# A six-layer transformer decoder on eight cores: experts tile by tile, a rotary bias as a column, and a router gate taken from the raw sum

## Chip, cores and metric

The kernel runs on 8 cores of one Trainium2 chip. Each core has its own 4 of the 32 batches and a copy of all weights; the cores don't talk to each other. The metric is device microseconds of the slowest core. TensorE is called PE below, VectorE DVE, ScalarE ACT, GpSimd POOL, and SP is the engine that issues most of the DMAs.

## What is computed

The input x is [32, 64, 128], all in fp32. Six sublayers follow one another, each as `x = layernorm(x + f(x))`; the reference, cut to what matters:

```python
# A: linear attention, 16 heads of 8: phi(q) (phi(k)^T v) / (phi(q) . sum phi(k)), phi = elu + 1
# B: cross attention on a context, causal, 16 heads, with biases
# C: weights = softmax(x @ gate_w + gate_b); the best 2 of 4 routed experts by weight,
#    shared = (relu(x @ sw1 + sb1) @ sw2 + sb2).sum / 2 over two shared experts
#    routed = sum of weight * (relu(x @ rw1 + rb1) @ rw2 + rb2)        (F = 512)
# D: causal self attention; q, k = x @ W.T + b, then rope: Y * cos + turned(Y) * sin
# E: cross attention with roles turned: keys and values from the context, a relative
#    position bias and a key mask
# F: probs = softmax(x @ Wr.T) over 8; y = (gelu(x @ W1[7] + b1[7]) @ W2[7] + b2[7]) * probs[7]
```

## The kernel before

A core has 256 tokens, held as two tiles t of 128 tokens. The engines' programs are written out by hand, each engine's instructions in a fixed order, and they meet through semaphores. An engine that waits holds all that stands behind it in its program. PE's passes for fp32 are two for each matmul.

**Start.** SP (L273 to L294) issues the loads in order: x transposed, the rows of biases, the second part of pack A (`wq_lin`, `bq_lin`, `block_mask`, `half_mask`, `ident`, 409 columns), the context, pack B, masks, the experts' weights, pack C, and so on. ACT's queue issues the first part of pack A. PE projects keys and values, waits for `s_pa` (all of pack A) and projects the queries (L328), then makes the state products (L337), which wait for phi_k of a tile from DVE (L882); DVE masks the states with `block_mask` (L896).

**Attentions B, D, E** (`attention_body` on each engine, L479, L795, L1010). For each tile and half of the heads: scores in PSUM (L418), a row maximum (L987) and a subtraction (L1001) on DVE, exponentials on ACT (L753), PE turns the probabilities (L432), ACT copies them (L772), PE multiplies with the values (L459); then DVE divides the heads, PE turns them, ACT copies, PE projects them out (L470), and DVE normalizes tile by tile (`collect`, `variance`, `normalize`), with the deviation from ACT's logarithm and exponential (L726, L728) or from POOL's power (L1189). `turn_x` and `take_xT` turn the normalized rows for the next layer. Between these, `keep_busy` (L305) issues bf16 matmuls of 512 columns on zeros whose result nobody reads.

**Experts C.** 24 hidden blocks of 128 features (`hidden`, L559, both tiles at once in 256 columns; `hidden_half`, L550, one tile) go through one of three PSUM banks and ACT's relu (`activate`, L792) into a ring of six, and from there into the output matmuls (L575). Blocks 0 to 3 are done as halves, tile 0's ahead of tile 1's (`first_tile`, `feed_forward`); the other 20 for both tiles; the last six outputs are those of tile 0 and then of tile 1. DVE makes the gate of four in ten small steps (`gate_step`) and adds the experts' outputs by their weights (L1094).

**Into D.** PE first writes the bias of the keys and queries into the four PSUM areas (`open_rotated`, L400), then adds the projections (`project_rotated`, L383). DVE multiplies by cos and sin (L975) and adds both halves (`rope_sum`, L982); ACT and POOL mask the keys by head (L745, L1231). POOL then adds a bias to the rows (L1216) and masks the keys of layer E in one instruction of 2048 elements (L1222).

**F and the end.** `gate(1, t)` gives tile t's eight logits from the normalized turned rows; DVE takes the maximum and subtracts it (`router_shift`), POOL takes e to that power (L1206), DVE sums, inverts and multiplies (`router_weight`), and the last sum (L1129) scales tile t's outputs by the gate. Two normalizations and two output DMAs end the kernel.

## Time and profile before

| | |
|---|---|
| median of 3 runs | 91.07 us (90.71 to 91.18) |
| the profiled execution | 90.18 us, span 88.0 us |
| PE, busy | 79.5 us, 90% of the span |
| PE weight loads, busy | 58.8 us, 67% |
| DVE, busy | 52.9 us, 60% |
| ACT, busy | 47.8 us, 54% |
| POOL, busy | 23.7 us, 27% |
| HBM read | 6.50 MB |

Times of rows are microseconds from the start of the span. In the chain of work each line is a piece of time and who held it. In the timeline the columns are the start, the time from start to end, engine, line, operation, what is written from what, the count of instructions, and in brackets the idle time before with what ended it. PE's instructions overlap, so that distances between starts say more than their lengths.

### The profile page before, as it was taken

The numbers are of one execution on the slowest core, as the hardware profiler recorded it, in microseconds if no ns is written. First come the engines' busy times: TensorE is split into PE (matmuls) and PEld (weight loads), VectorE is DVE, ScalarE is ACT, GpSimd is POOL, SyncE is SP. The second block draws the span as 40 slices with busy tenths as digits, with TensorE's granted clock in tenths as the row PEclk, the third lists the DMA queues.
The fourth block names the chain that finished last, engine by engine and source line by source line (L and its number), as shares of the span: only waits on it lengthen the run. The fifth ranks groups of instructions, "written<-read, shape, count | busy, mean of one in ns | idle before, by whom it ended". The sixth has DMA issues, their size and how long they took to land.

```text
span 88.0 us, 1860 instructions; the slowest of 8 cores (87.2 to 88.0 us)
## 1 busy us (share of the span) xinstructions
PE 79.5 (90%) x692; PEld 58.8 (67%) x692; DVE 52.9 (60%) x162; ACT 47.8 (54%) x122; POOL 23.7 (27%) x32
## 2 busy tenths in 40 slices
PE   6999996999989999999999998999989899999900
PEld 2595463347959899999999985347852278778700
DVE  0205899798734049952102758697765998742870
ACT  4115076479345655646464226969754488554850
POOL 7401156000002695000000025995000000227810
PEclk9999999999999999999999999999999999999999
DMA  1789899999995000000000000000000000000002
GB/s 13 129 220 257 229 281 272 300 346 331 255 134 205 2 0 0 4 0 0 7 0 0 0 0 0 0 0 7 0 0 0 0 0 7 0 0 0 0 0 60
DMA packets 3049, 6.73 MB, mean 77 GB/s; under 512 B 353, under 2 KB 1633, under 8 KB 3042
## 3 DMA queue, kind: packets, MB, share of 16 engines
q1 hardware_dynamic: 2754, 6.44, 27.4%
q10 hardware_dynamic: 288, 0.20, 0.7%
q8 instruction: 5, 0.08, 0.4%
q14 instruction: 2, 0.02, 0.0%
HBM read 6.50 MB, written 0.13 MB: 75 GB/s over the span
## 4 chain that ended last, share of the span: by engine, by line
PE 76%; DVE 11%; ACT 5%; issue 2%; POOL 2%; ACTq 0%; POOLq 0%
PE ps_s L559 10%; PE ps_m L459 7%; PE ps_s L575 6%; PE ps_s L418 5%; PE ps_s L305 4%; PE ps_t L432 4%; PE ps_m L575 4%; PE ps_s L550 3%; PE ps_t L575 3%; DVE row_max L987 3%; PE ps_m L470 3%; PE ps_m L305 2%; POOL g_exp L1206 2%; DVE heads L931 2%; DVE shifted L1001 2%
## 5 line engine op out<-in xcount | busy, mean ns | idle before, releaser
L792 ACT ACTIVATE shifted<-ps_s,pc 128x256 f32<-128x256 f32 (+1 forms) x36 | 14.5, 426 | 11.4 <-PE ps_s L559 7.6
L1189 POOL TENSOR_TENSOR rstd<-var_eps,minus_half 128x1 f32<-128x1 f32 x7 | 4.1, 584 | 48.5 <-DVE var_eps L944 48.5
L559 PE MATMUL ps_s<-xT,w_ff 128*128 128x256 f32 x40 | 11.9, 380 | 0.0
L987 DVE TENSOR_REDUCE row_max<-ps_s 128x16 f32<-128x1024 f32 x6 | 7.3, 1220 | 1.8 <-PE ps_s L418 1.7
L575 PE MATMUL ps_s<-w_ff,shifted 128*128 128x128 f32 x48 | 8.0, 280 | 0.0
L1001 DVE TENSOR_TENSOR shifted<-ps_s,row_max 128x512 f32<-128x512 f32 x12 | 7.7, 685 | 0.2
L575 PEld LDWEIGHTS ps_s<-w_ff,shifted 128*128 128x128 f32 x48 | 7.4, 191 | 0.6
L753 ACT ACTIVATE probs<-shifted 128x512 f32<-128x512 f32 x9 | 5.5, 631 | 2.4 <-DVE shifted L1001 2.3
L559 PEld LDWEIGHTS ps_s<-xT,w_ff 128*128 128x128 f32 x40 | 6.1, 192 | 0.0
L432 PE MATMUL ps_t<-pa,probs 128*128 128x128 f32 x36 | 5.7, 281 | 0.2
L432 PEld LDWEIGHTS ps_t<-pa,probs 128*128 128x128 f32 x36 | 4.0, 140 | 2.3 <-ACT probs L753 1.9
L550 PE MATMUL ps_s<-xT,w_ff 128*128 128x128 f32 x32 | 5.4, 291 | 0.1
L418 PE MATMUL ps_s<-k_heads_B,qT 64*64 64x512 f32 x32 | 4.8, 610 | 0.7 <-ACT qT L737 0.4
L1240 POOL TENSOR_TENSOR rel_keys<-rel,key_neg 128x1024 f32<-128x1024 f32 x2 | 4.7, 2358 | 1.7 <-DMA rel<-in_rel_table 1.7
L575 PEld LDWEIGHTS ps_m<-w_ff,shifted 128*128 128x128 f32 x32 | 4.8, 191 | 0.4
L575 PE MATMUL ps_m<-w_ff,shifted 128*128 128x128 f32 x32 | 4.9, 274 | 0.0
L305 PE MATMUL ps_s<-nothing 128*128 128x512 bf16 x10 | 4.0, 554 | 0.9 <-POOL nothing L1244 0.9
L550 PEld LDWEIGHTS ps_s<-xT,w_ff 128*128 128x128 f32 x32 | 4.2, 191 | 0.6 <-ACT shifted L792 0.4
L575 PE MATMUL ps_t<-w_ff,shifted 128*128 128x128 f32 x32 | 4.5, 280 | 0.1
L575 PEld LDWEIGHTS ps_t<-w_ff,shifted 128*128 128x128 f32 x32 | 4.1, 191 | 0.3 <-ACT shifted L792 0.3
L1094 DVE SCALAR_TENSOR_TENSOR y_C<-ps_m,g_weights,y_C 128x128 f32<-128x128 f32 x4 | 1.2, 347 | 4.5 <-PE ps_m L575 4.5
L772 ACT COPY probsT<-ps_t 128x512 f32<-128x512 f32 x6 | 3.5, 587 | 0.7 <-PE ps_t L432 0.4
(185 smaller groups left out, 165.3 us busy)
## 6 DMA issues: line engine op xcount, KB each, us to landing
w_ff<-in_w_experts SPq DMA_DIRECT2D x7, 512.0 KB, 12.9
pc<-in_pack_c SPq DMA_DIRECT2D x1, 605.0 KB, 10.8
rel<-in_rel_table SPq DMA_DIRECT2D x2, 256.0 KB, 17.1
b<-in_b_rows SPq DMA_DIRECT2D x1, 448.0 KB, 17.3
pb<-in_pack_b SPq DMA_DIRECT2D x1, 289.5 KB, 5.4
pa<-in_pack_a SPq DMA_DIRECT2D x1, 204.5 KB, 4.9
pb<-in_pack_b SPq DMA_DIRECT2D x1, 128.5 KB, 4.8
xT<-in_xT SPq DMA_DIRECT2D x1, 128.0 KB, 3.0
```

The source lines that it names most:

```text
L305: pe.matmul(bank_[:], nothing[:].broadcast_to([P, P]), nothing[:].broadcast_to([P, 512]), start=True, stop=True)
L418: mm = pe.matmul(ps_s[t][half][batch(b), :], q[rows_, batch(b)], k_heads[lay.name][rows_, t * BT + b, :, :], start=False, stop=True, skip_ ...
L432: mm = pe.transpose(ps_t[half][:, i * P:(i + 1) * P], probs[:, t, first:first + 2, :], ident)
L459: mm = pe.matmul(ps_m[t][batch(b), i * 2 * HV:(i + 1) * 2 * HV], probsT[:, t, i, batch(b)], v_heads[lay.name][:, t * BT + b, i, :], start= ...
L550: pe.matmul(h_bank[j % 3][:, tok(t)], w1(expert(f, 0), j), xT[:, 1 + 3 * f, tok(t)], start=True, stop=True).then_inc(s_mm1, 1)
L559: pe.matmul(h_bank[j % 3][:, 0:N], w1(e, j % FB), xT[:, 1 + 3 * f, :], start=True, stop=True)\
L575: pe.matmul(acc_bank[group][t][:, t * D:(t + 1) * D], h[:, (f * C_BLOCKS + j) % RING, tok(t)], w2(e, j % FB), start=first and t == 0 and g ...
L753: act.activation(probs[:, t, some, :], shifted[:, t, some, :], ACT.Exp, scale=HD**-0.5 if lay is not LAYER_E else 1.0).then_inc(s_exp, 1)
L792: act.activation(h[:, k % RING, some], h_bank[j % 3][:, some], ACT.Relu if f == 0 else ACT.Gelu, bias=W("C_b1" if f == 0 else "F_b1")[:, j ...
L987: dve.tensor_reduce(row_max[:, t, :], ps_s_tile[t][:].rearrange("p (h k) -> p h k", k=S), AX.X, ALU.max)\
L1001: dve.tensor_tensor(shifted[:, t, some, :], ps_s[t][half][:].rearrange("p (h k) -> p h k", k=S), row_max[:, t, some].unsqueeze(2).broadcas ...
L1240: pool.tensor_tensor(rel_keys[:, t, :, :], rel[:], key_neg[:, t, :].unsqueeze(1).broadcast_to([P, H, S]), ALU.add)\
```

## The change

At the start, `wq_lin` and `bq_lin` become a DMA of their own with a semaphore of their own, ahead of the rest of pack A. In the attentions, 15 of the `keep_busy` matmuls, at 11 places, go. In layer B, DVE normalizes tile 0 before it divides tile 1's heads, and tile 0's rows are turned before tile 1's heads. In the experts, blocks 0 to 7 (both shared experts) run as halves, all of tile 0 ahead of tile 1, blocks 8 to 19 for both tiles, and blocks 20 to 23 (the last routed expert) again as halves, tile 0 first; tile 1's output projection of layer B stands behind the second half block, ACT takes tile 0's deviation between tile 1's last activations, and DVE adds the shared experts ahead of the gate's steps. In D, the first key area of tile 0 gets no bias matmul: its projection starts the sum and DVE adds the bias as a column in two steps; the order of the areas, the projections and the rotary sums changes, the last query sum stands behind tile 0's maximum, and POOL waits for the query sums before layer E's keys. In F, the router's weights are centred over the features (`centre_gate`), tile 1's sum ahead of normalization is also made in turned form (`turned_sum`), and its logits come from those two (`gate_raw`), with the deviation multiplied in behind. The diff, cut:

```diff
-HALF_BLOCKS = 4
+APART = 2 * F // P
...
+TOGETHER = C_BLOCKS - FB
+STEPS_C = C_BLOCKS + APART + FB
...
+FIRST_A, SECOND_A = PACK_A["wkv_lin"].stop, PACK_A["bq_lin"].stop
...
-            sp.dma_start(pa[:, FIRST_A:], pack_a[:, FIRST_A:]).then_inc(s_pa, 16)
+            sp.dma_start(pa[:, FIRST_A:SECOND_A], pack_a[:, FIRST_A:SECOND_A]).then_inc(s_pa_q, 16)
+            sp.dma_start(pa[:, SECOND_A:], pack_a[:, SECOND_A:]).then_inc(s_pa, 16)
...
-                pe.wait_ge(s_pa, 16)
+                pe.wait_ge(s_pa_q, 16)
...
+                biased = (t, i) == (0, 0)
+                if biased:
...
+                    pe.wait_ge(s_sum_C[T - 1], SHARED_SUM + 2)
                 for kind in range(2):
                     mm = pe.matmul(rotated[t][i][:, kind * P:(kind + 1) * P], W("D_w" + TURNED[i][kind]),
-                                   xT[:, LAYER_D.norm, tok(t)], start=False, stop=True, skip_group_check=True)
+                                   xT[:, LAYER_D.norm, tok(t)], start=biased and kind == 0, stop=True, skip_group_check=True)
...
+                if i == 0:
+                    pe.wait_ge(s_sum_C[T - 1], SHARED_SUM + 1)
+                elif t == 0:
+                    pe.wait_ge(s_h, STEPS_C)
+                else:
+                    pe.wait_ge(s_sum_C[T - 1], SHARED_SUM + 3)
...
-                if lay is not LAYER_E:
-                    keep_busy(ps_m[0], 2 if lay is LAYER_B else 3)
                 turn_probs(lay, 0, 0)
-                keep_busy(ps_m[1], 1)
                 turn_probs(lay, 0, 1)
-                keep_busy(ps_m[1], 1)
                 attend(lay, 0, 0)
...
                               start=True, stop=True).then_inc(s_marked, 1)
-                    keep_busy(ps_t[0], 1)
+                    centre_gate()
+                elif lay is LAYER_B:
+                    turn_x(1, 0)
                 else:
-                    keep_busy(ps_t[0], 2 if lay is LAYER_B else 1)
-                if lay is LAYER_E:
...
+                if lay is LAYER_B:
+                    first_tile_C()
+                    return
+                if lay is LAYER_E:
+                    open_turned_sum()
...
-                    if lay is LAYER_E:
-                        gate(1, 0)
-                    first_tile(0 if lay is LAYER_B else 1)
-                    if lay is LAYER_E:
-                        gate(1, 1)
+                    turned_sum()
+                    gate(1, 0)
+                    first_tile_F()
...
+            def centre_gate():
+                pe.wait_ge(s_minus_mean, 1)
+                pe.matmul(ps_t[0][:, 0:NR], ident, W("F_gate"), start=True, stop=False)
+                pe.matmul(ps_t[0][:, 0:NR], minus_mean[:], W("F_gate"), start=False, stop=True)\
+                    .then_inc(s_centred_mm, 1)
...
+            def open_turned_sum():
+                pe.matmul(ps_s[1][1][:, 0:P], ident, xT[:, LAYER_E.norm, tok(1)], start=True, stop=False)
...
+            def turned_sum():
+                pe.matmul(ps_s[1][1][:, 0:P], W("E_wo"), headsT[:, 1, :], start=False, stop=True)\
+                    .then_inc(s_turned_sum_mm, 1)
...
+            def gate_raw():
+                pe.wait_ge(s_turned_sum, 1)
+                pe.matmul(logits_F[1], turned_y[:], gate_centred[:], start=True, stop=True).then_inc(s_gate_mm, 1)
...
+            def first_tile_C():
+                for j in range(APART):
+                    if j >= LAG:
+                        output(0, j - LAG, 0)
+                    hidden_half(0, j, 0)
+                    if j == 1:
+                        project_out(LAYER_B, 1)
+                    if j == 5:
+                        gate(0, 0)
+                turn_x(1, 1)
+                for j in range(APART - LAG, APART):
+                    output(0, j, 0)
...
+            def feed_forward_C():
+                for j in range(APART):
+                    if j >= LAG:
+                        output(0, j - LAG, 1)
+                    hidden_half(0, j, 1)
+                    if j == 2:
+                        gate(0, 1)
+                for j in range(APART, TOGETHER):
+                    hidden(j)
+                    for t in range(T):
+                        if t or j - LAG >= APART:
+                            output(0, j - LAG, t)
+                for j in range(TOGETHER, TOGETHER + LAG):
+                    hidden_half(0, j, 0)
                     for t in range(T):
                         output(0, j - LAG, t)
-                for t in range(T):
-                    for j in range(C_BLOCKS - LAG, C_BLOCKS):
-                        output(0, j, t)
+                hidden_half(0, C_BLOCKS - 1, 0)
+                for j in range(TOGETHER, C_BLOCKS):
+                    output(0, j, 0)
+                for j in range(TOGETHER, C_BLOCKS):
+                    hidden_half(0, j, 1)
+                    if j == C_BLOCKS - 2:
+                        output(0, TOGETHER, 1)
+                for j in range(TOGETHER + 1, C_BLOCKS):
+                    output(0, j, 1)
...
+            def first_tile_F():
+                for j in range(3):
+                    hidden_half(1, j, 0)
+                    if j == 1:
+                        gate_raw()
+                output(1, 0, 0)
+                hidden_half(1, 3, 0)
+                turn_x(4, 1)
+                open_last(1)
+                for j in range(1, F_BLOCKS):
+                    output(1, j, 0)
...
-            feed_forward(0)
-            pe.wait_ge(s_h, C_BLOCKS)
-            pe.wait_ge(s_sum_C[T - 1], SHARED_SUM + 3)
-            open_rotated(0, 0)
+            feed_forward_C()
+            turn_x(2, 0)
             open_rotated(0, 1)
+            project_rotated(0, 0)
+            project_rotated(0, 1)
             open_rotated(1, 0)
-            turn_x(2, 0)
+            turn_x(2, 1)
             open_rotated(1, 1)
-            project_rotated(0, 0)
-            turn_x(2, 1)
-            project_rotated(0, 1)
...
+            def take_centred():
+                act.wait_ge(s_centred_mm, 1)
+                act.copy(gate_centred[:], ps_t[0][:, 0:NR]).then_inc(s_centred, 1)
...
+            def take_turned_sum():
+                act.wait_ge(s_turned_sum_mm, 1)
+                act.copy(turned_y[:], ps_s[1][1][:, 0:P]).then_inc(s_turned_sum, 1)
...
-                take_headsT(lay, 1)
-                take_xT(lay.norm + 1, 0)
+                if lay is LAYER_B:
+                    take_xT(1, 0)
+                    take_headsT(lay, 1)
+                else:
+                    if following:
+                        take_centred()
+                    take_headsT(lay, 1)
+                    take_xT(lay.norm + 1, 0)
                 if following:
                     seed(1, 1)
                     take_q(following, 0)
+                    deviation(lay.norm + 1, 1)
                 else:
+                    if lay is LAYER_E:
+                        take_turned_sum()
                     act.wait_ge(s_pc, 16)
-                    for j in range(3):
+                    for j in range(APART if lay is LAYER_B else F_BLOCKS):
                         activate(lay is LAYER_E, j, t=0)
-                if following:
-                    deviation(lay.norm + 1, 1)
-                if not following:
-                    activate(lay is LAYER_E, 3, t=0)
...
+            def feed_forward_C():
+                for j in range(APART):
+                    activate(0, j, t=1)
+                take_gate()
+                for j in range(APART, TOGETHER):
+                    activate(0, j)
+                for t in range(T):
+                    for j in range(TOGETHER, C_BLOCKS):
+                        if t and j == TOGETHER + 2:
+                            deviation(2, 0)
+                        activate(0, j, t=t)
...
+                if (t, i) == (0, 0):
+                    for kind, table in enumerate(("cos", "sin")):
+                        last = dve.scalar_tensor_tensor(
+                            rotating[:, t, i, kind, :].rearrange("p (b s) -> p b s", b=BT),
+                            rotated[t][i][:, kind * P:(kind + 1) * P].rearrange("p (b s) -> p b s", b=BT),
+                            W("D_bk_columns")[:, kind:kind + 1], W(table).unsqueeze(1).broadcast_to([P, BT, S]),
+                            ALU.add, ALU.mult)
+                    last.then_inc(s_rope_mul, 1)
+                    return
...
+                    if lay is LAYER_D and t == 0:
+                        rope_sum(1, 1)
...
-                divide_heads(1, lay)
-                normalize(n, 0, y_sum[0])
+                if lay is LAYER_B:
+                    normalize(n, 0, y_sum[0])
+                    divide_heads(1, lay)
+                else:
+                    divide_heads(1, lay)
+                    normalize(n, 0, y_sum[0])
...
+                    router_maximum(0)
                     router_shift(0)
+                    router_maximum(1)
                 normalize(n, 1, y_sum[1])
+                if lay is LAYER_E:
+                    router_shift(1)
...
+                if t:
+                    dve.wait_ge(s_rstd_power, BY_POWER.index((4, 1)) + 1)
+                    dve.tensor_scalar(g_shifted[:, t, :], logits_F[t], g_max[:, t:t + 1], rstd[:, t, :], ALU.subtract,
+                                      ALU.mult).then_inc(s_gate, 1)
...
+                shared_bias()
+                for t in range(T):
+                    start_sum_C(t)
+                dve.wait_ge(s_mm2[T - 1], SHARED)
+                for t in range(T):
+                    add_sum_C(t, 1, acc_bank[0][t][:, t * D:(t + 1) * D], 1.0 / NS)
...
                             collect(2, t, y_C[:, t, :])
+                            variance(2, t)
                             if t == 0:
-                                variance(2, 0)
-                normalize(2, 0, y_C[:, 0, :])
-                variance(2, 1)
+                                normalize(2, 0, y_C[:, 0, :])
+                rope_products(0, 0)
+                rope_sum(0, 0)
                 normalize(2, 1, y_C[:, 1, :])
...
-            rope_products(0, 0)
-            rope_sum(0, 0)
             rope_products(0, 1)
+            rope_sum(0, 1)
             rope_products(1, 0)
+            rope_sum(1, 0)
             rope_products(1, 1)
-            rope_sum(0, 1)
-            rope_sum(1, 1)
-            rope_sum(1, 0)
...
+            pool.memset(minus_mean[:], -1.0 / D).then_inc(s_minus_mean, 1)
...
+            pool.wait_ge(s_rope_q, T)
             mask_keys("E", slice(0, HH))
```

## Rows read from the trace of the kernel before

**Rows 1.** The page, parts 2 and 4: granted clock by slice, chain by engine and line.

```profile
PEclk9999999999999999999999999999999999999999
...
PE 76%; DVE 11%; ACT 5%; issue 2%; POOL 2%; ACTq 0%; POOLq 0%
...
PE ps_s L559 10%; PE ps_m L459 7%; PE ps_s L575 6%; PE ps_s L418 5%; PE ps_s L305 4%; PE ps_t L432 4%; PE ps_m L575 4%; PE ps_s L550 3%; PE ps_t L575 3%; DVE row_max L987 3%; PE ps_m L470 3%; PE ps_m L305 2%; POOL g_exp L1206 2%; DVE heads L931 2%; DVE shifted L1001 2%
```

**Rows 2.** Chain in order of time, the start (start us, us, what).

```profile
1.96 5.10 DMA pa<-in_pack_a
...
7.11 0.70 PE ps_m L328 x2
```

**Rows 3.** Timeline of the start (start, duration, engine, line, operation, idle before).

```profile
2.36 0.43 SPq L277 DMA_DIRECT2D ctxT<-in_ctxT  x1
...
5.65 0.61 PE L324 MATMUL ps_s<-pa,xT 128*128 128x128 f32 x4
...
6.64 0.48 DVE L882 SCALAR_TENSOR_TENSOR phi_k<-exp_k,relu_k 128x128 f32<-128x128 f32 x2
...
7.74 0.52 PE L337 MATMUL ps_s<-v_ones,phi_k 64*128 64x144 f32 x4
```

**Rows 4.** Timeline of layer D's value products; busy times 86 to 87 by window.

```profile
59.92 1.08 PEld L459 LDWEIGHTS ps_m<-v_heads_D,probsT 128*64 128x64 f32 x32 [0.32 <-ACT probsT L772]
...
86.00:87.00 1.00, 0.00 (x0) 0.00 (x0) 0.04 (x1) 0.00 (x0) 0.00 (x0) 0.59 0.28 78
```

**Rows 5.** Chain in order of time, expert layer and layer D's first scores.

```profile
26.40 0.74 PE ps_s L550 x6
...
31.10 0.43 PE ps_s L559 x2
...
47.56 1.78 PE ps_t L575 x16
...
54.52 1.19 PE ps_s L418 x8
```

**Rows 6.** Timeline from the expert layer's end to layer D's first subtraction.

```profile
49.70 0.29 ACT L726 ACTIVATE log_var<-mean_var,eps 128x1 f32<-128x1 f32 x1 [1.63 <-DVE mean_var L940]
...
50.26 0.35 DVE L951 TENSOR_SCALAR x_new<-y_C,mean_var,rstd 128x128 f32<-128x128 f32 x1
...
51.56 0.35 DVE L951 TENSOR_SCALAR x_new<-y_C,mean_var,rstd 128x128 f32<-128x128 f32 x1 [0.67 <-POOL rstd L1189]
...
52.88 1.28 ACT L745 ACTIVATE k_heads_D<-qkT,pa 128x128 f32<-128x128 f32 x4 [0.29 <-DVE qkT L982]
...
53.19 0.61 PE L383 MATMUL ps_s<-xT,pc 128*128 128x128 f32 x4
...
57.00 1.29 DVE L1001 TENSOR_TENSOR shifted<-ps_s,row_max 128x512 f32<-128x512 f32 x2
```

**Rows 7.** Timeline: GpSimd's masks and one small DVE step beside one.

```profile
28.58 4.66 POOL L1240 TENSOR_TENSOR rel_keys<-rel,key_neg 128x1024 f32<-128x1024 f32 x2 [0.78 <-DMA rel<-in_rel_table]
...
32.57 0.69 DVE L1048 TENSOR_TENSOR g_probs<-g_exp,g_inv 128x8 f32<-128x8 f32 x1
...
57.13 3.63 POOL L1222 TENSOR_TENSOR k_heads_B<-kT_E,pa 128x2048 f32<-128x2048 f32 x1
```

**Rows 8.** Chain in order of time, the end.

```profile
80.57 0.28 ACT xT L732
...
81.82 1.66 POOL g_exp L1206
...
84.14 0.36 DVE y_F L1129
```

**Rows 9.** Timeline of the end.

```profile
79.31 1.65 POOL L1206 TENSOR_TENSOR g_exp<-base_e,g_shifted 128x8 f32<-128x8 f32 x1
...
81.63 1.32 ACT L792 ACTIVATE shifted<-ps_s,pc 128x128 f32<-128x128 f32 x4 [0.80 <-PE ps_s L550]
...
82.38 1.11 PE L575 MATMUL ps_t<-w_ff,shifted 128*128 128x128 f32 x8
```

More of the change, by code:

```diff
@@ new lines, in feed_forward_C, with feed_forward_F @@
+                for j in range(TOGETHER + 1, C_BLOCKS):
[11 more added lines that the diff above has]
+                    output(1, j, 0)
+            def feed_forward_F():
+                for j in range(F_BLOCKS):
+                    hidden_half(1, j, 1)
+                for j in range(F_BLOCKS):
+                    output(1, j, 1)
@@ L852, in _ @@
             attention_body(LAYER_B)
-            feed_forward(0)
-            deviation(2, 0)
+            feed_forward_C()
             take_xT(2, 0)
@@ L1097, in feed_forward_C @@
             def feed_forward_C():
-                for step in range(2, GATE_STEPS):
-                    gate_step(step)
                 shared_bias()
@@ L1102, in feed_forward_C @@
                     start_sum_C(t)
+                dve.wait_ge(s_mm2[T - 1], SHARED)
+                for t in range(T):
+                    add_sum_C(t, 1, acc_bank[0][t][:, t * D:(t + 1) * D], 1.0 / NS)
+                for step in range(2, GATE_STEPS):
+                    gate_step(step)
                 dve.wait_ge(s_gate, GATE_STEPS)
@@ L1320, in arrays @@
         part[f"D_b{n}_turned"] = part[f"D_b{n}"][:, turned]
+    part["D_bk_columns"] = column(np.concatenate([part["D_bk"], part["D_bk_turned"]], 1))
     for layer in "BDE":
```

109 lines of the change are left out of this document (44 added, 65 removed).

## Prediction

> **What bounds the kernel now.** I read the page's chain of work first, then the chain in order of time, then timelines of the places where the chain leaves TensorE (PE). The chain lies on PE for 76% of the span, and PE's granted clock is full in every slice [rows 1]. So either PE's passes have to become fewer, which this change hardly does, or the places where PE waits have to shrink. The reader is to see three such places. At the start the chain sits in the DMA of pack A's second part until 7.06, and the query projection L328 follows it [rows 2]. Around the expert layer, PE works tile by tile with waits at the front, and at the back both tiles' last outputs come together, after which normalization, rotation and key masking follow one another until the scores of layer D at 54.52 [rows 5, 6]. At the end, tile 1's last gate goes through a transposition, a copy, a matmul, two VectorE (DVE) steps and GpSimd's power before the final sum at 84.14 [rows 8].
>
> **Start.** PE finishes issuing the key and value projections near 6.1 [rows 3] and then waits for all of pack A, though L328 needs only 129 of its 409 remaining columns. The change sends those as a transfer of their own. The state products behind L328 also need phi_k of tile 0, which is the first of two DVE steps in 0.48 us from 6.64 [rows 3]: ready near 6.9. They start at 7.74 now [rows 3]. So the gain is at most 0.8, and any landing of the small transfer before 6.5 gives all of it. The trace has no transfer of this size here; between landing at once (PE free at 6.1) and landing with the whole at 7.06, I take the early side, since a third of the bytes is nearest to that. The rest of pack A is issued one issue later, 0.43 [rows 3], thus lands up to 7.5, and the block mask in it is first used by DVE after the state products, at 7.6: covered by a hair. If the cover is gone, every further 0.1 us of lateness costs 0.1. All later transfers also move up to 0.43 back; context and pack B are wanted only after 9. **Take -0.75, ends 0 and -0.8.**
>
> **Filler matmuls taken out of the attentions.** They run while PE would wait anyway: the value products start when ScalarE (ACT) has copied the turned probabilities, not when the filler ends [rows 4]. All 11 such places are alike: **0**, if the clock stays up.
>
> **Experts, front.** From 26.40 to the first block of both tiles at 31.10, PE does 8 half hidden blocks and 5 outputs (26 passes), two gates and one transposition [rows 5]. A pass of 128 columns costs 1.78/16 = 0.111 [rows 5], the gates 0.34 each and the transposition 0.14 by their share of that chain, in all 3.7 of the 4.7 us; about 1.0 is waiting. Splitting blocks costs nothing: two halves are 0.444 against 0.43 for a block of 256 columns [rows 5]. With eight blocks of tile 0 ahead of tile 1, the waiting for tile 1's rows is covered. DVE now normalizes tile 0 before it divides tile 1's heads, which makes tile 1's output projection some 0.5 late; its rows are then wanted after 18 half blocks or outputs, 0.7 us of reserve. Without that cover it would cost the 0.5. So PE would finish at 48.4 instead of 49.34.
>
> **Experts, back.** Now tile 0's last output is six passes before the end, 48.67. After the change 16 passes of tile 1 follow it, and it ends at 48.4 - 1.78 = 46.6. But ACT takes tile 0's deviation ahead of tile 1's last two activations. From 46.6, DVE sums, takes statistics and aggregates (1.0 in the present order, 48.67 to the logarithm at 49.70 [rows 6]), ACT needs 0.5 (49.70 to 50.2, x_new of tile 0 following at 50.26 [rows 6]), then two activations of 0.32 [rows 9], then two outputs: PE ends at about 49.2. Of the 1.0 won, 0.1 is left for tile 1; tile 0's normalized rows are ready at 48.7 instead of 50.6, but their transposition stands behind tile 1's last output in PE's order.
>
> **Rotary part.** Transposition of tile 0 at 49.2 instead of 50.67; copy and projection, 50.4. DVE's two new products with the bias as a column cost between 0.42 (one step of 256 columns now, which the trace has in the same form) and 0.7 (two steps of 0.35, as long as a 128-column step with a scalar [rows 6]); I take 0.7, the nearer form. With the rotary sum it ends at 51.5, and only then does DVE normalize tile 1: 51.5 against 51.56 [rows 6]. So tile 1 gains nothing, and what is late next is PE's order: tile 1's transposition and copy end at 52.6, four projections of two passes follow, ending at 53.5 as now [rows 6], the two masks take 0.54, and the scores of tile 0 start at about 54.05 instead of 54.52 [rows 5], because the rotary query sum no longer follows all products. ACT's four key masks take 1.28 [rows 6] from 52.55, to 53.85: just covered. The maximum comes 0.47 earlier; behind it the change puts a rotary sum of 0.2, so the first subtraction moves from 57.00 to 56.75 [rows 6]. The scores of tile 1 wait for that sum: 56.8, as now; their maximum starts when DVE is free, 58.05. **Take -0.25, ends +0.2 (masks or products late) and -0.47.**
>
> **GpSimd's big mask.** It now waits for both query sums. It runs 3.63 from 57.13 [rows 7] and would run from 56.8 on; its result is wanted only by layer E's scores, in the next attention: **0**. The wait matters in the other direction: a DVE step with both inputs in SBUF, g_probs, took 0.69 for 8 elements a partition and ended at 33.26, just after GpSimd's key masks ended at 33.24 [rows 7]. A rotary sum falling under the big mask could be held like that. Behind the waiting instruction GpSimd has only layer E's deviations. For the same reason the shared-bias sums, moved ahead of the gate steps, may be held until 33.2; the shared experts' output that they precede is done at about 35.5 by the same count of passes, so 0.
>
> **Layer D to E.** The centred gate puts four short passes and one small ACT copy where one filler was, ahead of turned heads that wait for DVE: between 0 and +0.1, taken as 0.
>
> **Tail.** Tile 1's gate no longer needs its normalized rows. Three added matmuls delay tile 0's gate and first activation by about 0.1. GpSimd's first power starts at 79.4 instead of 79.31 [rows 9] and ends at 81.05; the second, which waited until 81.82 [rows 8], follows directly and ends at 82.7, 0.77 earlier. The other arm: PE's outputs of tile 1 end at 83.5 now [rows 9]; the copy of tile 1's rows at 80.57 [rows 8] moves to 80.3, tile 1's four activations (1.32 [rows 9]) follow the hidden halves, and the outputs end at 83.25. Sum, reciprocal and product bring the power's arm to 83.45. So the final sum moves from 84.14 to 83.45: **-0.7, ends 0 and -0.77.**
>
> **Sum.** -0.75 - 0.25 - 0.70 = -1.70. The profiled execution took 90.18 us, 2.18 of it outside its span of 88.0; this gives 88.5. The median of the runs shown is 91.07, 0.89 above the profiled one; the same step from it gives **89.4**, my forecast.
>
> **Rivals.**
> *The small transfer lands with the rest.* Then the start gives nothing: 91.07 - 0.95 = 90.1. For it: the chain shows 5.10 us from issue to landing [rows 2], so a fixed share dominates; against it: 0.5 us earlier suffices for most. Chance 0.09. This is also the case in which that part doesn't do what it says.
> *The expert layer's back gives its gain away.* If DVE is behind at tile 0's last sum, ACT stands at the deviation, tile 1's last activations and outputs slide, and with them everything from tile 1's rows on. From 0.25 of slide the rotary term is gone; 0.5 more gives 89.4 + 0.75 = 90.1. Chance 0.09.
> *The tail's bound is another.* Tile 0's late gate or PE's outputs hold the sum at 84: 90.1. Chance 0.06.
> *The clock falls.* The trace shows a grant of 0.59, on the way from 2.4 to 1.2 GHz, in 86 to 87, after PE had done nothing since 83.5 [rows 4]. Without fillers, PE's idle stretches in the attentions grow to 0.4 to 0.7 us, still far shorter than that. The price: the value products L459 and turns L432 hold 7% and 4% of the span on the chain [rows 1], about 3.2 us in each of three layers; at half clock they would take twice as long, so one layer gives 89.4 + 3.2 = 92.6, slower; it decides from 1.7 us of doubled passes on. Chance 0.08. The Trainium skill, page "TensorE: Matmul & The Clock Gate", section on the HAM clock gate, says that the throttled state is the default and that activity releases it; by that rule taking filler out speaks against this change, and the time would be this rival's. The rows of before agree only in that an idle PE lost its clock at the end.
> *Two parts miss*: 90.4 to 91.2, the same within what can be measured. Chance 0.06.
>
> **How the numbers follow.** The forecast itself has 0.62, between 88.6 and 89.9 from the ends above. About 0.5% is what a measurement of this kernel can tell from no change: 90.6 to 91.5. Forecast and the three single misses make 0.86; of the latter I give 0.06 to "same", since they can come with a small loss. Faster 0.80, same 0.12, slower 0.08. The range 88.6 to 90.5 leaves out the clock, most of the double misses and a little on the low side.
>
> **What would show it.** Right, if the query projection starts near 6.1 and the state products near 7.0; tile 0's last expert output is some 2.6 us ahead of tile 1's, with ACT's deviation between activations; the scores of D start about 0.5 sooner relative to the attention of B, and the first subtraction 0.25; the second power follows the first without a gap; the clock row stays full. Wrong, if L328 still starts near 7, if PE stalls over 1 us in the last expert, if tile 1's rows of layer D come later than now, or if passes of 128 columns take 0.22.

## The result and the profile after

The changed kernel takes **90.05 us** (median of 20 runs, 89.00 to 94.58) against 91.07 (20 runs, 90.24 to 91.27) for the kernel before: ratio 0.9887, 95% interval 0.9856 to 0.9919. The gain is 1.02 us where 1.70 was forecast. Medians here and below are of all runs, while ratios leave out runs over about 1.5% above the kernel's fastest and runs at a lowered granted clock, such as the one profiled with this result (0.85 to 0.86 on all cores), so that the rows below are from another execution of the same kernel (after_third, below).

Its page, of its slowest core, the granted clock by slice and the chain by engine, as in [rows 1]:

```profile
PEclk9999999999999999999999999999999999999999
...
PE 61%; DVE 22%; ACT 6%; issue 4%; POOL 3%; ACTq 0%; POOLq 0%
```

The clock row stays full without the fillers, and part of the chain has moved from PE (76% before) to DVE, whose share doubled from 11%.

The timeline of the same execution, of core 3 (columns as in [rows 3]). Its first row maximum of layer B stands at 16.12 us, that of the profiled core of before at 16.14, so its times can be laid beside [rows 2 to 9] as they are:

```profile
3.84 1.06 PE L327 MATMUL ps_t<-row 128*128 128x128 f32 x4
...
5.26 0.29 POOL L1308 CAST id<-pa 128x128 bf16<-128x128 f32 x1 [1.97 <-DMA pa<-in_pack_a]
...
6.70 0.60 PE L341 MATMUL ps_m<-xT,pa 128*128 128x256 f32 x2
...
7.24 0.48 DVE L969 SCALAR_TENSOR_TENSOR phi_k<-exp_k,relu_k 128x128 f32<-128x128 f32 x2
...
7.67 0.52 PE L350 MATMUL ps_s<-v_ones,phi_k 64*128 64x144 f32 x4 [0.37 <-DVE phi_k L969]
...
48.67 0.35 DVE L1038 TENSOR_SCALAR x_new<-y_C,mean_var,rstd 128x128 f32<-128x128 f32 x1 [0.66 <-ACT rstd L794]
48.95 0.74 PE L618 MATMUL ps_t<-w_ff,shifted 128*128 128x128 f32 x4 [0.25 <-ACT shifted L867]
49.52 0.27 PE L375 MATMUL ps_t<-pa,x_new 128*128 128x128 f32 x1
...
51.55 0.29 DVE L1078 TENSOR_TENSOR qkT<-rotating 128x128 f32<-128x128 f32 x1
51.76 0.34 DVE L1038 TENSOR_SCALAR x_new<-y_C,mean_var,rstd 128x128 f32<-128x128 f32 x1
...
54.36 1.09 PE L441 MATMUL ps_s<-k_heads_D,qkT 64*64 64x512 f32 x8
...
56.68 0.28 DVE L1078 TENSOR_TENSOR qkT<-rotating 128x128 f32<-128x128 f32 x1
56.88 1.28 DVE L1097 TENSOR_TENSOR shifted<-ps_s,row_max 128x512 f32<-128x512 f32 x2
57.02 1.19 PE L441 MATMUL ps_s<-k_heads_D,qkT 64*64 64x512 f32 x8 [0.42 <-DVE qkT L1078]
57.05 3.63 POOL L1336 TENSOR_TENSOR k_heads_B<-kT_E,pa 128x2048 f32<-128x2048 f32 x1 [0.42 <-DVE qkT L1078]
...
79.06 3.26 POOL L1320 TENSOR_TENSOR g_exp<-base_e,g_shifted 128x8 f32<-128x8 f32 x2
...
81.82 1.11 PE L618 MATMUL ps_t<-w_ff,shifted 128*128 128x128 f32 x8
...
82.38 0.15 DVE L1192 TENSOR_REDUCE g_sum<-g_exp 128x1 f32<-128x8 f32 x1
...
83.03 0.35 DVE L1246 SCALAR_TENSOR_TENSOR y_F<-ps_t,g_probs,x_new 128x128 f32<-128x128 f32 x1
```

Read from the bottom: both powers are now one block from 79.06, and the final sum stands at 83.03, not 84.14 [rows 8]. Tile 0's rows of layer D are transposed at 49.52, about 1.1 earlier, but its scores start at 54.36, only 0.16 before 54.52 [rows 5]. And the state products start at 7.67, as late as 7.74 [rows 3], though pack A is there at 5.26. On core 5 of the same execution they start nearly 1.0 earlier, by the forecast's 7.0:

```profile
3.84 0.71 PE L327 MATMUL ps_t<-row 128*128 128x128 f32 x4
...
6.69 0.52 PE L350 MATMUL ps_s<-v_ones,phi_k 64*128 64x144 f32 x4 [0.37 <-DVE phi_k L969]
```

That difference is why one core is not enough. In the table each stretch is the distance between the same two instructions, the median of the eight cores (the first line differs by up to 1.0 between the cores of one execution, the others by 0.04, but for one core that halts in the expert layer, last section):

| stretch | before | changed | difference | forecast |
|---|---|---|---|---|
| span's start to B's first row maximum | 15.88 | 15.97 | +0.1 | -0.75 |
| to D's first row maximum | 39.60 | 39.42 | -0.18 | -0.47 |
| to D's first logarithm | 7.97 | 7.97 | 0.00 | +0.22 |
| to E's second row maximum | 6.81 | 6.81 | 0.00 | 0 |
| to the last logarithm | 14.60 | 13.71 | -0.89 | -0.70 |
| from B's first maximum on | 68.99 | 67.91 | -1.08 | -0.95 |

Everything behind the start gives 1.08, and the start nothing in this pair of executions. So the question for the chip was: what became of the start, and is the rest made of the parts that were meant to make it?

### The profile page after: what moved, and what is told of

Its sections match the earlier page's. It is cut to its first block, busy times and chain, and to the rows that moved or that the text cites. A ratio compares the mean times of both kernels' runs of the same rounds, so it can differ in the third digit from the quotient of the medians.

```text
span 92.6 us, 1896 instructions; the slowest of 8 cores (90.2 to 92.6 us)
## 1 busy us (share of the span) xinstructions
PE 83.2 (90%) x697; PEld 62.9 (68%) x697; DVE 52.4 (57%) x163; ACT 50.1 (54%) x132; POOL 24.0 (26%) x33
## 4 chain that ended last, share of the span: by engine, by line
PE 72%; DVE 13%; ACT 6%; DMA 3%; issue 2%; POOL 1%; ACTq 0%; DVEq 0%; POOLq 0%
PE ps_s L593 9%; PE ps_s L441 7%; PE ps_s L618 7%; PE ps_s L602 7%; DVE row_max L1083 5%; PE ps_t L618 5%; PE ps_m L618 4%; PE ps_m L482 4%; DMA row<-in_rows 3%; PE ps_t L455 2%; DVE shifted L1097 2%; ACT probs L827 2%; PE ps_m L493 2%; PE ps_s L366 1%; PE ps_s L369 1%
## 5 line engine op out<-in xcount | busy, mean ns | idle before, releaser
L867 ACT ACTIVATE shifted<-ps_s,pc 128x128 f32<-128x128 f32 (+1 forms) x44 | 16.6, 395 | 12.2 <-PE ps_s L593 5.9
L593 PE MATMUL ps_s<-xT,w_ff 128*128 128x128 f32 x64 | 12.2, 297 | 0.0
L593 PEld LDWEIGHTS ps_s<-xT,w_ff 128*128 128x128 f32 x64 | 10.0, 210 | 0.2 <-ACT shifted L867 0.2
L618 PE MATMUL ps_s<-w_ff,shifted 128*128 128x128 f32 x48 | 9.3, 300 | 0.0
L602 PE MATMUL ps_s<-xT,w_ff 128*128 128x256 f32 x24 | 8.0, 422 | 0.0
L618 PE MATMUL ps_t<-w_ff,shifted 128*128 128x128 f32 x32 | 5.4, 301 | 0.2 <-ACT shifted L867 0.2
L618 PE MATMUL ps_m<-w_ff,shifted 128*128 128x128 f32 x32 | 5.4, 296 | 0.0
L602 PEld LDWEIGHTS ps_s<-xT,w_ff 128*128 128x128 f32 x24 | 3.9, 201 | 0.0
L1336 POOL TENSOR_TENSOR k_heads_B<-kT_E,pa 128x2048 f32<-128x2048 f32 x1 | 3.6, 3632 | 0.7 <-DVE qkT L1078 0.7
```

Of the source, the lines that this page charges most:

```text
L593: pe.matmul(h_bank[(mine - 1) % 3][:, tok(t)], w1(expert(f, j), j % FB), xT[:, 1 + 3 * f, tok(t)], start=True, stop=True).then_inc(s_mm1, 1)
L602: pe.matmul(h_bank[(step(0, j) - 1) % 3][:, 0:N], w1(e, j % FB), xT[:, 1, :], start=True, stop=True)\
L618: pe.matmul(acc_bank[group][t][:, t * D:(t + 1) * D], h[:, (f * C_BLOCKS + j) % RING, tok(t)], w2(e, j % FB), start=first and f == 0 and ( ...
L867: act.activation(h[:, k % RING, some], bank_[:, some], ACT.Relu if f == 0 else ACT.Gelu, bias=W("C_b1" if f == 0 else "F_b1")[:, j:j + 1]) ...
```

## The experiments

**The changed kernel again**, with no edit.

> The changed kernel itself, for a profile at full clock. Its time is 0.9887 of the kernel before, 90.05 us; the forecast had 89.4. Theory by the steps of the forecast: relative to layer B's attention the scores of D start 0.5 us sooner, the second power follows the first without a gap and the last sum is 0.7 us sooner than before relative to the scores of E. Second theory, on why less came than forecast: the wait for pack A at the start was there on cores 0 to 2 alone; on cores 3 to 7 of the kernel before the state products waited for phi_k, not for pack A, and these cores are as slow as core 2 (87.7 to 88.0 us). Then the start gives the slowest core nothing and the sum is 0.95 us.

Measured: ratio 0.9886 (0.9855 to 0.9917), the same as in the first comparison. The medians lie only 0.27 apart, 90.03 us (12 runs) against 90.30: in six of the 12 runs one core took 88.3 to 91.3 us, where the slowest core of the other six took 87.0 to 87.7. On five of these six long cores the granted clock is 0.99 or more, so the clock doesn't explain them; they left no trace. The changed kernel's times spread more than those of the kernel before, and a median gains less than the ratio says.

**Pack A's rest in one piece**, which undoes the start:

```diff
-            sp.dma_start(pa[:, FIRST_A:SECOND_A], pack_a[:, FIRST_A:SECOND_A]).then_inc(s_pa_q, 16)
-            sp.dma_start(pa[:, SECOND_A:], pack_a[:, SECOND_A:]).then_inc(s_pa, 16)
+            sp.dma_start(pa[:, FIRST_A:], pack_a[:, FIRST_A:]).then_inc(s_pa, 16)
...
-                pe.wait_ge(s_pa_q, 16)
+                pe.wait_ge(s_pa, 16)
```

> The changed kernel with the rest of pack A in one transfer again and the query projection waiting for all of it. By the forecast the start is worth 0.75 us, so this is 90.8 us, ratio 0.997 to the kernel before. By the second theory (only cores 0 to 2 waited for pack A) the slowest core loses 0 to 0.2 us: 90.1 to 90.25, ratio 0.989 to 0.991, while the mean over the cores loses some 0.3 us.

Measured: 90.07 us, ratio 0.9938 (0.9905 to 0.9971). In the runs that the ratios keep, a core's span is 86.78 us in the mean of 72, against 86.53 (48 of the kernel above): the transfer of its own is worth about 0.25 on a core, a third of the 0.75. For the kernel's time, which is that of the slowest core, the ratios give 0.47 and the medians of all runs nothing (90.07 and 90.03). The trace of before shows why, on its core 3, where the forecast had read core 2 alone (timeline, kernel before):

```profile
3.84 1.06 PE L314 MATMUL ps_t<-row 128*128 128x128 f32 x4
4.70 1.06 PE L316 MATMUL ps_s<-row 128*128 128x128 f32 x4
5.55 0.65 PE L321 MATMUL ps_t<-pa,xT 128*128 128x128 f32 x4
5.91 0.29 POOL L1194 CAST id<-pa 128x128 bf16<-128x128 f32 x1 [2.61 <-DMA pa<-in_pack_a]
...
6.49 0.60 PE L328 MATMUL ps_m<-xT,pa 128*128 128x256 f32 x2
```

Here L328 waits for nothing: pack A is there at 5.91, and PE arrives at 6.49 because its first passes took 1.06 per line, not 0.61 as four such passes take later. In that execution three cores of eight waited for pack A, by 0.4 to 0.9 us; the other five, whose first line took 1.06, were as slow (spans 87.7 to 88.0). Theory from here: the slowest core's start is set by how long PE's first passes stay slow.

**No fillers ahead of the first passes**, and **eleven in place of seven**, which test that theory (short looks, for the start alone):

```diff
-                keep_busy(ps_s[1][1], START_FILL)
```

> The changed kernel without the seven fillers in front of the first passes. If the start hangs on TensorE's clock being still low at its first passes, the bias passes of the first line take 1.06 us or more on every core, the state products start 0.9 to 1.6 us later than with fillers, and B's first row maximum lies between 16.6 and 18 us on all cores, where it lay between 15.0 and 16.5. If the start hangs on the transfers of pack A, as the recorded term had it, nothing moves: TensorE's first passes wait for the rows anyway.

```diff
-START_FILL = 7
+START_FILL = 11
```

> The changed kernel with eleven fillers in place of seven in front of the first passes, so that these start up to 1.7 us later. If the low clock at the start is what makes cores differ, the first bias passes take 0.6 to 0.7 us on nearly all cores, the cores' first row maxima lie closer together (within 1.0 us, not 1.5), about 0.5 us later in the mean, with the slowest core hardly later than 16.5. If the transfers set the start, the cores differ as before and every core is later by the length of the fillers, up to 1.7 us.

Measured without fillers: B's first maximum at 16.07 to 17.11 on the eight cores (median 16.68), 0.7 later than with seven. PE on core 3 (timeline):

```profile
3.70 1.19 PE L326 MATMUL ps_t<-row 128*128 128x128 f32 x4 [3.70 <-DMA row<-in_rows]
4.68 1.06 PE L328 MATMUL ps_s<-row 128*128 128x128 f32 x4
5.54 1.06 PE L333 MATMUL ps_t<-pa,xT 128*128 128x128 f32 x4
6.39 1.06 PE L336 MATMUL ps_s<-pa,xT 128*128 128x128 f32 x4
7.24 1.06 PE L340 MATMUL ps_m<-xT,pa 128*128 128x256 f32 x2
```

Every line is slow on this core, the first three on all eight, and the transfers, which had not changed, no longer matter: the theory holds, though its price is smaller than the 0.9 to 1.6 expected. With eleven fillers B's first maximum lies at 15.82 to 17.41 (median 16.94). The forecast spread of under 1.0 is missed: four cores still have a first line of 0.89 to 1.06, four one of 0.60 to 0.69, and the later start costs 1.0 in the median. So fillers bring the fast passes earlier, but when a core gets them still differs, eleven bring them no earlier than seven (times in the last section), and seven is the better number of the three.

**GpSimd's big mask without its wait** for the query sums:

```diff
-            pool.wait_ge(s_rope_q, T)
```

> The changed kernel without GpSimd's wait for the query sums ahead of layer E's keys. If the two-input DVE sum is held while GpSimd's mask runs (as g_probs seemed to be), the mask starts some 0.5 us ahead of the last rotary sum and holds it for about 3 us, and the first subtraction of D with it: some 3 us slower, 93 us, ratio 1.02. If they don't hold each other, the time is that of the changed kernel, ratio 0.989.

Measured: 95.95 us, ratio 1.0508 (1.0443 to 1.0572), some 6 us over the changed kernel, twice the expected loss. Timeline of core 3, then busy time by window (of PE, its loads, DVE, ACT, POOL, then the granted clock, DMA share and GB/s):

```profile
55.53 3.63 POOL L1336 TENSOR_TENSOR k_heads_B<-kT_E,pa 128x2048 f32<-128x2048 f32 x1
55.62 3.69 DVE L1078 TENSOR_TENSOR qkT<-rotating 128x128 f32<-128x128 f32 x1
59.23 1.27 DVE L1097 TENSOR_TENSOR shifted<-ps_s,row_max 128x512 f32<-128x512 f32 x2
59.36 2.08 PE L441 MATMUL ps_s<-k_heads_D,qkT 64*64 64x512 f32 x8 [3.83 <-DVE qkT L1078]
...
65.10 1.12 PE L455 MATMUL ps_t<-pa,probs 128*128 128x128 f32 x4
```

```profile
56.00:58.00 2.00, 0.00 (x0) 0.00 (x0) 2.00 (x1) 0.00 (x0) 2.00 (x1) 1.00 0.00 0
58.00:60.00 2.00, 0.64 (x4) 0.40 (x8) 2.00 (x3) 0.00 (x0) 1.16 (x1) 0.62 0.00 0
60.00:62.00 2.00, 2.00 (x11) 0.63 (x4) 1.02 (x2) 1.17 (x2) 0.00 (x0) 0.50 0.00 0
```

The query sum, 0.28 otherwise, takes 3.69: it ends as the mask ends. This is g_probs of [rows 7] at full size, and the Trainium skill, page "SBUF — State Buffer", section "SBUF: two separate sides", says the same of a VectorE operation with two SBUF inputs beside a GpSimd one: whoever starts first holds the shared port pair to its end. The first subtraction comes 3.4 later after the maximum (4.76, not 1.34). The rest of the loss is the clock: PE does nothing for 3.8 us, its grant falls to the lower level, 1.2 GHz, and on four of eight cores the next stretch, from D's second maximum to its first logarithm, takes 7.3 us, not 5.3. The wait on GpSimd is thus no ornament; it carries the change's new order.

**All fifteen fillers back** in the three attentions:

```diff
+                if lay is not LAYER_E:
+                    keep_busy(ps_m[0], 2 if lay is LAYER_B else 3)
                 turn_probs(lay, 0, 0)
+                keep_busy(ps_m[1], 1)
                 turn_probs(lay, 0, 1)
+                keep_busy(ps_m[1], 1)
...
```

> The changed kernel with all 15 filler matmuls back at the 11 places of the attentions. By the forecast they stand under waits and cost nothing: 0 to 0.2 us slower, ratio 0.989 to 0.991, and the granted clock is as without them. If they cost their 15 x 0.21 us on the path it is up to 3 us slower. If the clock falls without them, this is faster than the changed kernel, and the difference shows in the granted clock of the attentions.

Measured: 89.87 us (89.60 to 90.06), ratio 0.9955 (0.9932 to 0.9977). Their price is not zero: layer D's stretch from first maximum to first logarithm is 8.44, not 7.97, the others are 0.03 to 0.06 over the changed kernel's. From B's first maximum to the last logarithm it takes 68.53, so of the gain of 1.08 in the table 0.62 comes with leaving the fillers out. In the medians of all 12 runs it doesn't show: 89.87 with fillers, 90.03 without, since no run with them is above 90.06. Timeline of core 1, the beginning of D's attention:

```profile
57.75 0.82 PE L318 MATMUL ps_m<-nothing 128*128 128x512 bf16 x3
58.42 0.60 PE L455 MATMUL ps_t<-pa,probs 128*128 128x128 f32 x4
```

Three fillers stand back to back between the last scores and the first turn. In the old order the scores of tile 1 start 0.4 sooner after the maximum and the fillers fall into a gap; in the new one there is no gap left. So that cover, which the forecast took for granted at all places, is gone at one.

**Tile 1's last gate again from its normalized rows** (the centred gate, the turned raw sum and the scaled subtraction out, one filler in the place of the centred gate):

```diff
-                    turned_sum()
...
+                    gate(1, 1)
...
-                    if j == 1:
-                        gate_raw()
```

> Undoes one part: tile 1's last gate again from its normalized and transposed rows, and one filler in the place of the centred gate's passes. If tile 1's gate set the end, the stretch from the second maximum of E to the last logarithm goes back from 13.7 to 14.6 us and the median to 0.998 (0.995 to 1.001) of that of before, about 0.9 us over the changed kernel. If the recorded term was right as sized, 0.7 us over it (0.996). If tile 0's gate or TensorE's outputs set the end anyway, nothing changes: 0.989.

Measured: 90.27 us against 90.27, ratio 1.0007 (0.9982 to 1.0032). Beside it the changed kernel, with no edit (after_third), had 89.56 and 0.9925 (0.9894 to 0.9956):

> The changed kernel as it is, for stage lengths at full clock. If the gain is made of layer D (0.24), the way to D (0.1 to 0.2) and the tail (0.9), the stretch from the second maximum of E to the last logarithm is 13.7 us against 14.6 before, from the second maximum of D to layer D's first logarithm 5.27 against 5.51, and the median is 0.987 to 0.991 of that of before. If instead the start carries the gain, these stretches differ by under 0.1 from before and the first row maximum of B lies 0.7 earlier on every core.

whose rows and stretches stand above. Undoing the gate takes the stretch from E's second maximum to the last logarithm from 13.71 back to 14.47 and costs 0.7 us in all. The other 0.13 of that stage against before (14.60) is not the gate's; 0.05 of it are the fillers. GpSimd and the final sum (timeline, core 4):

```profile
79.05 1.65 POOL L1305 TENSOR_TENSOR g_exp<-base_e,g_shifted 128x8 f32<-128x8 f32 x1
...
81.47 1.65 POOL L1305 TENSOR_TENSOR g_exp<-base_e,g_shifted 128x8 f32<-128x8 f32 x1 [0.78 <-DVE g_sum L1175]
...
83.80 0.35 DVE L1231 SCALAR_TENSOR_TENSOR y_F<-ps_t,g_probs,x_new 128x128 f32<-128x128 f32 x1
```

The second power waits 0.78 again (for the shift that DVE ends at 81.4), and the sum follows it by the same distance. The gap was the gain.

**Tile 1's rotary query sum ahead of tile 0's maximum**, the part of the rotary change that a row spoke against:

```diff
-                    maximum(lay, t)
                     if lay is LAYER_D and t == 0:
                         rope_sum(1, 1)
+                    maximum(lay, t)
```

> Moves one thing in VectorE's order: in layer D the rotary query sum of tile 1 stands ahead of tile 0's maximum again. If the scores of tile 1 and the first subtraction are late because they stand behind that sum, the sum runs in VectorE's idle stretch ahead of the maximum, the first subtraction starts 0.28 us after the maximum's end earlier, the second maximum about 0.4 us earlier, and the median falls 0.28 us (ratio to before about 0.986). GpSimd's big mask then starts at about 55 instead of 57 us. If that mask slows the maximum and the subtractions beside it, or if the end of layer D hangs on tile 1's later work, no gain: 0.989, or a loss.

Measured: 89.47 us, ratio 0.9921 (0.9887 to 0.9954); the interval can't tell it from the changed kernel, the trace can. The first subtraction comes 0.08 sooner after the maximum (1.26 for 1.34), the second maximum 0.24 (2.46 for 2.70), the first logarithm 0.12 (7.85 for 7.97). The expected 0.28 is missed because the subtraction was only 0.08 late behind the sum; tile 1's scores gained the rest, and half of that does not reach the end. The sum itself is held, by GpSimd's turned keys this time (timeline, core 2):

```profile
54.55 1.05 POOL L1345 TENSOR_TENSOR k_heads_D<-qkT,pa 128x512 f32<-128x512 f32 x1 [1.41 <-DVE qkT L1078]
54.84 0.91 DVE L1078 TENSOR_TENSOR qkT<-rotating 128x128 f32<-128x128 f32 x1
...
55.68 1.22 DVE L1083 TENSOR_REDUCE row_max<-ps_s 128x16 f32<-128x1024 f32 x1
```

**Tile 0's deviation behind tile 1's last activations:**

```diff
-                        if t and j == TOGETHER + 2:
-                            deviation(2, 0)
                         activate(0, j, t=t)
+                deviation(2, 0)
```

> Moves one thing in ScalarE's order: tile 0's logarithm and exponential of layer C's norm stand behind the last two activations of tile 1 instead of ahead of them. If they push TensorE's last outputs back, and with them tile 1's rows, the outputs end 0.3 to 0.5 us sooner and the scores of D start 0.25 us sooner: 89.8 us, ratio 0.986. If tile 0's rows are what layer D waits for, these come 0.6 us later, their transposition only 0.1 to 0.2 us later since it stands behind the outputs anyway, and the time stays or grows by up to 0.2 us: 0.989 to 0.991.

Measured: 89.67 us, ratio 0.9928 (0.9903 to 0.9953), not to be told from the changed kernel's 0.9925, but D's first maximum comes at 39.68 behind B's, 0.26 later than 39.42. ACT's detour costs PE 0.25 (row at 48.95) and brings tile 0's rows 0.66 earlier. That rival falls: the back of the expert layer is rightly ordered, and tile 0's rows do lie on the path.

**Two moves in DVE's order together**, tile 1's normalization ahead of tile 0's key sum, and the query sum ahead of the maximum as above:

```diff
-                rope_sum(0, 0)
                 normalize(2, 1, y_C[:, 1, :])
+                rope_sum(0, 0)
```

> The changed kernel with two moves in VectorE's order: tile 0's rotary key sum stands behind tile 1's normalization, not ahead of it, and tile 1's rotary query sum ahead of tile 0's maximum. If layer D's first scores are late because tile 1's rows wait 0.3 us for tile 0's rotary sum and four projections of tile 1 stand ahead of the scores on TensorE, the first maximum of D comes 0.2 us earlier (39.2 us behind B's first, not 39.42), the rest of D is 0.12 us shorter as in the run with the sum alone, and the median is about 0.3 us under the changed kernel's (ratio to before 0.988 to 0.990 where the changed kernel had 0.9925 on this chip). If the key masks, which now start 0.35 us later, take the place of tile 1's rows, the first maximum does not move and 0.1 us is left.

Measured: **88.95 us** (88.72 to 90.36) against 90.36, ratio 0.9844 (0.9824 to 0.9865). D's first maximum comes at 39.15 behind B's (0.27 sooner), the rest is as with the sum alone, and from B's first maximum on it takes 67.52, 0.39 under the changed kernel. Timeline of core 6 (its start is 0.21 later than that of the rows above):

```profile
51.69 0.34 DVE L1038 TENSOR_SCALAR x_new<-y_C,mean_var,rstd 128x128 f32<-128x128 f32 x1
51.96 0.28 DVE L1078 TENSOR_TENSOR qkT<-rotating 128x128 f32<-128x128 f32 x1
...
54.30 1.09 PE L441 MATMUL ps_s<-k_heads_D,qkT 64*64 64x512 f32 x8
```

Tile 1's rows are 0.28 sooner in the stage, and the scores of tile 0 follow at once, since four projections of tile 1 stand ahead of them on PE. This version beats both kernels. Against the changed one 0.39 is shown, by the stretches; the medians of 88.95 and 89.56 differ by more but are from separate comparisons.

## Why the prediction was right or wrong

**The start** was the step that failed. "Take -0.75, ends 0 and -0.8": it measured +0.1 by the table, 0.25 of gain on a mean core, and between 0 and 0.47 on the slowest, so well short of the term by every measure. The landing of the small transfer was read rightly: at full clock it held PE on two cores seen, by under 0.2 us, and the state products start at 6.69 to 6.91 on the three cores of after_third with the fastest first passes, as forecast (7.0). What was missed is that the chain of one core showed that core's wait, while five others were held by their own slow first passes and as late. A gain on three cores of eight does little for the slowest one. By the table the start alone is 0.85 short of its term, and what lies behind it 0.13 better, where the sum came out 0.68 too large.

**The expert layer** had its mechanism right: tile 0's rows come before tile 1's outputs, with the deviation between activations and a stall of 0.25 on PE. Sizes were off: of the "about 1.0" of waiting at the front only about half went. An estimate: at 0.11 for a pass, some 0.4 us of waiting is left between PE's first half block (25.88) and its first block for both tiles (33.87) on core 3. So tile 0's transposition came at 49.52, not 49.2, and all behind it 0.3 late. The order of the blocks was not undone by itself.

**The rotary part** was forecast at -0.47 for the first maximum and -0.25 for the first subtraction; it measured -0.18 and -0.10. The scores' place, 54.05, was 54.36 by that same 0.3. That "tile 1 gains nothing" and sets the scores through PE's order was right, and the last experiment shows it to be the bound. At D's first logarithm -0.18 is left, because leaving the fillers out (0.47 in D) pays for the new order, in which D's second maximum comes 0.24 later after the first. The bias as a column has no run of its own: what it gives is not shown apart from the rest of the way to D.

**The fillers** were taken as 0 at every place, though the rows showed only one. In B and E they are nearly that (0.03 to 0.06); in D they would now cost 0.47, so leaving them out is worth 0.62 in all. The rival of the falling clock came once, on one core: of 64 core traces (after_third, one_pack_a, no_start_fill, more_start_fill, tail_undone, which has one filler left, sum_first, deviation_late and rows_and_sum) one shows the grant fall in layer B's attention (eleven start fillers, core 6, columns as above):

```profile
20.00:21.00 1.00, 0.92 (x26) 0.81 (x26) 1.00 (x2) 0.99 (x3) 0.00 (x0) 1.00 1.01 348
...
22.00:23.00 1.00, 1.00 (x7) 0.96 (x6) 0.55 (x2) 0.32 (x1) 0.00 (x0) 0.50 1.12 301
```

The turns and value products double for 3 us and the core loses 1.0, not 3.2. The 16 core traces with fillers (before, and with all fillers back) show none; that is too few to say that the fillers prevent it. The Trainium skill, page "TensorE: Matmul & The Clock Gate", Part 1, makes activity the condition of the full clock; this core and the run without GpSimd's wait agree with it, the other 63 show that the attentions' idle stretches seldom suffice.

**GpSimd's wait** was costed at 0 with a warning that a sum under the big mask would be held. Both stand: with it the way from D's first logarithm to E's second maximum is 6.81 as before, and without it the kernel takes 5% more than the kernel before, 6% more than the changed one.

**The tail** was forecast at -0.7, ends 0 and -0.77, and the gate alone measured 0.76: right in mechanism and size, the powers back to back and the sum 0.7 behind their end. The delay of 0.1 that the added matmuls were to bring to tile 0's gate did not come. PE's outputs end at 82.9, so they are the next bound, 0.1 ahead of the sum at 83.03.

**The sum** came out at -1.0 for -1.7, faster as forecast and inside the range of 88.6 to 90.5: the start is missing, the rotary part 0.07 smaller at D's logarithm, the last stage 0.19 larger. The range held because it was drawn to hold one miss. The forecast's own 88.6 to 89.9 did not, and those bounds don't follow "from the ends above" either: all low ends together, -2.04, give 89.0. That what lies behind the start came so near its term (-1.08 for -0.95) is in part luck: with the fillers in, the new order gives 0.46, and the 0.62 of leaving them out stood at 0 in the sum.

## What to carry to other kernels

Before a wait on the slowest core's chain is priced, look at the same place on all the other cores: if they come as late for another reason, the wait is worth little, however clearly the chain shows it. After a reordering, price anew whatever was free because it stood in a gap, fillers above all, and keep a VectorE step with two SBUF inputs from starting under a long GpSimd operation, by a wait if need be.

## What was not expected of the hardware

**A halt of PE that no wait explains.** In 4 of the same 64 core traces PE stops two to three microseconds into the expert layer. Core 1 of the execution shown above (timeline):

```profile
27.61 0.28 PE L593 MATMUL ps_s<-xT,w_ff 128*128 128x128 f32 x1
28.59 0.38 PE L593 MATMUL ps_s<-xT,w_ff 128*128 128x128 f32 x1 [0.70 <-issue]
```

It costs 0.7 to 1.0 us, always ends between 28.59 and 28.71, and the core that halts is each time the slowest of its execution. On those four cores an instruction transfer of 16 KB starts at 25.65 to 26.34 us, amid the experts' weights, and ends at 27.1 to 27.5; on the other 60 it starts between 15.99 and 25.38 and ends by 26.6. The Trainium skill, page "Runtime: NRT & Kernel Launch", section "Instruction fetch mechanics", says that a sequencer fetches its next block by its own DMA queue, mostly hidden. That the transfer's lateness causes the halt is suggested by the times and was not tried, nor whether such halts make the long cores of after_again.
